# The bf16 and rounded copies of the keys taken from PSUM instead of SBUF

**Trace summary.** The page is one execution under the profiler, slowest core; times in us unless marked ns, Lnnn a source line. Parts: engine busy times, 40 slices in busy tenths (PEclk is TensorE's granted clock), DMA queues, the critical chain, the costliest instruction groups (busy, mean ns, idle before and its releaser), DMA issues. The chain is left out here.

```text
span 515.6 us, 13986 instructions; the slowest of 8 cores (504.5 to 515.6 us)
## 1 busy us (share of the span) xinstructions
PE 447.6 (87%) x5310; PEld 334.0 (65%) x5310; DVE 330.2 (64%) x978; ACT 303.0 (59%) x692; POOL 159.0 (31%) x153
## 2 busy tenths in 40 slices
PE   4877969999899989989898989899989578699996
PEld 4344647666576767767676768586656456577874
DVE  5868395776945785487738783778744303695663
ACT  1441565885666676568646764778757485463331
POOL 6536380261503422251407050522000040143510
PEclk9997897997899998999899989999988979899999
DMA  7959673374059004920275007700771950000000
GB/s 178 238 141 147 132 129 63 87 126 83 3 144 147 4 4 109 152 33 4 78 133 84 3 26 155 113 2 13 173 112 48 321 142 3 0 2 1 1 0 17
DMA packets 19274, 43.15 MB, mean 84 GB/s; under 512 B 4865, under 2 KB 6369, under 8 KB 19081
## 3 DMA queue, kind: packets, MB, share of 16 engines
q1 hardware_dynamic: 19209, 42.27, 40.6%
HBM read 32.04 MB, written 10.08 MB: 82 GB/s over the span
## 5 line engine op out<-in xcount | busy, mean ns | idle before, releaser
L658 ACT ACTIVATE probs<-scores 128x400 f32<-128x400 f32 (+1 forms) x384 | 177.3, 507 | 80.2 <-PE scores L1086 79.2
L998 PE MATMUL slot<-k_r,Qm 128*128 128x480 f32 (+1 forms) x312 | 139.9, 481 | 12.6 <-DVE mx L753 6.4
L1086 PE MATMUL scores<-Qp,Kp 99*128 99x200 bf16 (+1 forms) x768 | 124.4, 260 | 9.2 <-ACT probs L658 7.9
L753 DVE TENSOR_REDUCE mx<-slot 128x1 f32<-128x484 f32 x104 | 68.3, 657 | 73.3 <-PE slot L998 73.3
L1086 PEld LDWEIGHTS scores<-Qp,Kp 99*128 99x128 bf16 (+1 forms) x768 | 60.2, 104 | 55.4 <-issue 22.1
L1100 PE MATMUL o_ps<-probs,V 128*9 128x100 f32 (+1 forms) x3072 | 89.8, 260 | 2.5 <-issue 2.5
L1100 PEld LDWEIGHTS o_ps<-probs,V 128*9 128x9 f32 (+1 forms) x3072 | 64.8, 94 | 22.2 <-issue 8.8
L998 PEld LDWEIGHTS slot<-k_r,Qm 128*128 128x128 f32 x312 | 59.8, 200 | 24.6 <-DVE mx L753 10.1
L757 DVE CUSTOM_DVE_ANT_0 over<-slot,over 128x480 f32<-128x480 f32 x104 | 67.7, 651 | 6.2 <-PE slot L998 5.5
L638 ACT ACTIVATE over<-slot 128x480 f32<-128x480 f32 x104 | 60.1, 578 | 18.8 <-PE slot L998 18.6
L528 POOL TENSOR_TENSOR key_space<-key_space 128x480 f32<-128x480 f32 (+1 forms) x24 | 26.9, 1121 | 115.0 <-DVE key_space L741 109.3
(11 more groups left out here) (238 smaller groups left out, 632.6 us busy)
## 6 DMA issues: line engine op xcount, KB each, us to landing
kscr<-key_space SPq DMA_DIRECT2D x8, 1083.0 KB, 7.3
Kp<-kscr SPq DMA_DIRECT2D x8, 1083.0 KB
Kp<-kscr SPq DMA_DIRECT2D x8, 722.0 KB
expert_space<-in_f_wgu SPq DMA_DIRECT2D x1, 4096.0 KB, 17.6
Kp<-kscr SPq DMA_DIRECT2D x8, 361.0 KB
ctx<-in_ctxT SPq DMA_DIRECT2D x4, 541.5 KB, 15.2
expert_space<-in_f_w SPq DMA_DIRECT2D x1, 2048.0 KB, 21.2
Qp<-qscr SPq DMA_DIRECT2D x8, 150.0 KB
```

Source lines behind the costliest of these rows:

```text
L658: nc.scalar.activation(probs[0:w, n % NP_], scores[0:w, n % NE, 0:QW], ACT.Exp).then_inc(exped, 1)
L753: now_read(nc.vector.tensor_reduce(mx[:, 0, i:i + 1], src[:, 0:CUT[1]], AX.X, ALU.max), step, kind, n)
L998: last = nc.tensor.matmul(slot[:, 0:CUT[part + 1] - CUT[part]], rounded(Qm[:, j % 2, cols(i // NTH, P)]), rounded(k_r[:, j % 2, CUT[part]: ...
L1086: last = nc.tensor.matmul(scores[0:KW[n], unit % NE, cols(a, 2 * NQ)], Kp[0:ROWS + SH, nb, g, KS[n]:KS[n] + KW[n]], Qp[0:ROWS + SH, nb, co ...
```

**Starting point.**

- time of 3 runs, median: 516.77 us (515.17 to 517.99)
- span of the profiled execution, slowest core: 515.6 us (cores: 504.5 to 515.6)
- TensorE busy: 447.6 us (87%)
- VectorE busy: 330.2 us (64%), 978 instructions
- ScalarE busy: 303.0 us (59%)
- GpSimd busy: 159.0 us (31%)
- mean granted TensorE clock, core 0: 0.945

**Task.**

```python
B, Nq, D = 32, 100, 128          # queries
Nk, DC, H, hd = 1444, 96, 16, 8  # context rows, their width, heads
q = (layernorm(x) @ Wq + bq)     # 16 heads of 8
k = (ctx @ Wk + bk)
v = (ctx @ Wv + bv)
attn = softmax(q @ k.T * hd ** -0.5)
x = x + tanh(g_xattn[l]) * ((attn @ v) @ Wo + bo)
x = x + tanh(g_ffn[l]) * ffn[l](layernorm(x))   # l = 0: 16 experts with attention, l = 1: 8 experts, top 2
```

**Change tried.** VectorE's two operations on a third of the keys read the PSUM slot and add the bias themselves. They come at the place of the K user in VectorE's order (units 5, 6 and 10) in place of units of their own (6, 9 and 12), the bf16 copy first. VectorE waits for ScalarE's evacuation of the same third (`k_evac`), and the slot is now given back by VectorE's second operation, no longer by ScalarE. The semaphore `k_round` goes; who waited for it waits for the slot to be read.

```diff
-K_SPLIT_AT = (6, 9, 12)
...
-def key_split_at(step, i):
-    return K_SPLIT_AT[i] + (SECOND_LATER if step == STEPS[1] else 0)
...
                     if kind == "K":
                         if i == 0 and j >= 1:
                             act.wait_ge(k_split, NTH * j)
-                            act.wait_ge(k_round, NTH * j)
+                            wait_read(act, step - 1, "K", THIRD_OF[DIFF])
                         wait_full(act, step, kind, i)
-                        done = nc.scalar.activation(k32[:, CUT[i]:CUT[i + 1]], src[:, 0:CUT[i + 1] - CUT[i]],
-                                                    ACT.Identity, bias=bk_sb[:, j // B:j // B + 1])
+                        nc.scalar.activation(k32[:, CUT[i]:CUT[i + 1]], src[:, 0:CUT[i + 1] - CUT[i]],
+                                                    ACT.Identity, bias=bk_sb[:, j // B:j // B + 1]).then_inc(k_evac, 1)
+                        return
...
                 def high_keys(step, i):
                     j = prep(step)
-                    wait_read(dve, step, "K", i)
+                    dve.wait_ge(k_evac, NTH * j + i + 1)
                     if i == 0 and j >= 1:
                         dve.wait_ge(k_out, 16 * j)
-                    third = slice(CUT[i], CUT[i + 1])
+                    third, mine = slice(CUT[i], CUT[i + 1]), bk_sb[:, j // B:j // B + 1]
+                    src = slot_of(step, "K", i)[:, 0:CUT[i + 1] - CUT[i]]
+                    nc.vector.tensor_scalar(ks[:, 0, third], src, mine, None, ALU.add).then_inc(k_hi, 1)
                     if i == THIRD_OF[DIFF]:
-                        nc.vector.tensor_tensor(rounded(k_r[:, j % 2, third]), k32[:, third], k32[:, CUT[1]:CUT[2]],
-                                                ALU.subtract).then_inc(k_round, 1)
+                        last = nc.vector.scalar_tensor_tensor(rounded(k_r[:, j % 2, third]), src, mine, k32[:, CUT[1]:CUT[2]],
+                                                              ALU.add, ALU.subtract)
                     else:
-                        nc.vector.tensor_copy(rounded(k_r[:, j % 2, third]), k32[:, third]).then_inc(k_round, 1)
-                    nc.vector.tensor_copy(ks[:, 0, third], k32[:, third]).then_inc(k_hi, 1)
+                        last = nc.vector.tensor_scalar(rounded(k_r[:, j % 2, third]), src, mine, None, ALU.add)
+                    now_read(last, step, "K", i)
...
                     if kind in "MN":
                         maximum(step, kind, i)
+                    elif kind == "K":
+                        high_keys(step, i)
...
-                        for i in range(NTH):
-                            if s == key_split_at(step, i) and prep(step) is not None:
-                                high_keys(step, i)
...
                     elif kind in "MN":
                         part = THIRD_OF[i % NTH]
...
-                        pe.wait_ge(k_round, NTH * j + part + 1)
+                        wait_read(pe, j - 2, "K", part)
```

More of the change, by code:

```diff
@@ L371, in pipeline @@
         w_in, rows_in, experts_in, chain = sem("w_in"), sem("rows_in"), sem("experts_in"), sem("chain")
-        k_hi, k_round, k_res, k_split, k_out = (sem(n) for n in ("k_hi", "k_round", "k_res", "k_split", "k_out"))
+        k_hi, k_evac, k_res, k_split, k_out = (sem(n) for n in ("k_hi", "k_evac", "k_res", "k_split", "k_out"))
         qx_ok, q_split, q_out, qm_ok = (sem(n) for n in ("qx_ok", "q_split", "q_out", "qm_ok"))
```

**After the run.** Run time went up by 1.2%.

| | before | after |
|---|---|---|
| time, median | 517.38 us (4 runs, 515.17 to 518.31) | 522.52 us (4 runs, 522.2 to 524.87) |
| ratio to before | 1 | 1.0118, interval 1.0083 to 1.0153 |
| mean span of the 8 cores in the profile | 511.4 us | 515.4 us |
| mean granted TensorE clock of the cores | 0.947 | 0.942 |
| TensorE's waits, mean of the cores | 59.2 us | 60.7 us |

A forecast was written before the change was run, and what follows sets the result against it. The prediction took the kernel as bound by TensorE working through four rotating PSUM slots that VectorE and ScalarE give back. Terms of +1.1 us, twice +0.5 us and near zero summed to +2 us: 518.5 us, range 511 to 524.

The forecast's parts named there:

- the sum: Whole kernel: +1.1 us in the first step, +0.5 us in each of the next two, near zero later: +2 us.
- VectorE's work is a wash: VectorE's 48 operations on keys: 33 us before, 31 us after; thirds 0 and 1 grow, third 2 sheds.
- Exposed start: First step: evacuations lengthened by three thirds of 1.3 us end near 19.0, delaying the first product by about 1.1 us.
- The steady steps near zero: Six later steps: a bank held 0.7 to 1 us longer against about 1.2 us shed at third 2, net near zero.
- The held bank: PSUM slot of the keys: VectorE waits for ScalarE's 0.66 us, then takes 1.3 us more before the bank is free.
- The way out that I named: Third 2, steady steps: if its contended pair paces them, 6 x 1.2 us back, about 511 us; faster had chance 0.24.

**Why the prediction was right about the sign and wrong about the place.**

The main cause of the slower time: reading third 0 of the keys from PSUM makes the add of the heads, which follows on VectorE and reads two operands in SBUF, begin just behind the start of a GpSimd operation and take 1.24 us instead of 0.29, in five of the eight passes, in a chain for which TensorE waits. With the changed kernel left as it is and GpSimd alone made to start its split after that add, the add took 0.29 us again and the ratio to before went from 1.0118 to 0.9974 (517.77 us). With third 0 alone read from PSUM the whole loss is there (ratio 1.012), with third 0 alone left in SBUF none of it (0.9938). Whether the two longer copies of third 0 cost something of their own beside the collision is open: the intervals of 0.9974 (0.9949 to 0.9999) and 0.9938 (0.9913 to 0.9963) overlap.

- **Time.** I predicted 518.5 us within 511 to 524, equally likely the same or slower. It came out at 522.5 us: on the side that the sum pointed to and inside the range, but with three times the loss (5.1 us against the 1.7 us from the 516.8 us known then). That the side was right is in part luck: the sum had its loss at the start, and the measured one came from the steps that it put near zero.
- **VectorE's work is a wash: held, nearly.** I had the 48 copies at 33 us before and 31 after, at 0.65 us each from the reductions; they took 0.71 us each, 34.2 us. The contended operations did vanish: the subtraction of the last third went from 1.189 to 0.707 us. But much of that is the new place and not the reading of PSUM, for with all copies at the new place and read from SBUF it took 0.760 us; there the rounded copy of the second third was long instead, at 1.084 us.
- **Exposed start: the mechanism held, the gain of it for the sum didn't.** I charged 1.1 us for the first product of the maxima and 0.5 us for each of the next two steps. The first product came 1.5 us later on core 0. The keys of all three steps are made before the end of pass 0, and there the mean of the cores was 0.9 us later (104.7 us against 103.8), less than the cores of the kernel before differ among themselves (100.1 to 106.5 us). With GpSimd's later start this stretch took 106.0 us, and the kernel was fast all the same.
- **The steady steps near zero: the step that failed.** I set about 1 us of a bank held longer against 1.2 us shed at the last third, as if microseconds on VectorE were worth the same wherever they fall. From the end of pass 0 to the end of pass 5 the cores lost 3.3 us (260.5 to 263.8), most of the 4.0 us of the mean span. The thirds are not alike. With thirds 1 and 2 alone read from PSUM this stretch took 258.0 us, 2.5 us less than before, and the kernel 515.84 us, ratio 0.9938. With third 0 alone read from PSUM the stretch took 266.4 us and the kernel 525.22 us. What I hadn't looked at is what stands behind third 0 in VectorE's order: the heads, whose add then meets GpSimd.
- **The held bank: a wrong reason.** I made the later release of the slot a cost. With the copies at their new place and the slot held, but the keys read from SBUF, the kernel took 517.43 us, ratio 0.9972; with the place alone 519.52 us, ratio 1.0024. Neither can be told from the kernel before, and VectorE's wait for ScalarE is part of both. With the slot held for two copies of 0.71 us, and only GpSimd's start put off, the ratio was 0.9974.
- **The way out that I named.** I gave as the faster case that the contended operations of the last third pace the steady steps, for about 511 us. There is something in it: the change has a gain, and it shows at a ratio of 0.9938 once third 0 is left in SBUF. Third 0 ate it. Which of the long operations gives the gain is not shown; at the new place the long one is mostly the rounded copy of the second third.

The loss adds up in a second way, as an account and not as a proof. TensorE's waits rose by 1.5 us (59.2 to 60.7, mean of the cores), and the span times the share of clock not granted rose by 2.7 us (27.3 to 30.0), which together is 4.2 us to set against the 4.0 us of the mean span. On core 0 the clock was at 1.2 GHz for part of the 6 us that follow TensorE's stand before the transposes of the heads around 165 us (granted 0.72), and full there once five extra products a pass filled the stand. But that kernel still took 523.37 us, with the products' own time in it, so the lower clock wasn't shown to be worth its share.

Why a read of PSUM is longer, and why a small add is held up, both fit the Trainium skill. Its page "VectorE: DVE Perf Modes", section "Why PSUM operands drop a tier", says that VectorE's 2x mode with two ports needs both SBUF read ports, that PSUM has only one read port for it, and that fp32 from PSUM is therefore held to 1x. The trace agrees in so far as the copy went from 0.40 us uncontended to 0.71 us. Its page "SBUF — State Buffer", section "SBUF: two separate sides", says that VectorE and GpSimd share a port pair as an exclusive lock for a whole instruction, and that a VectorE instruction with two SBUF inputs takes part against a GpSimd one that reads SBUF. The trace agrees: the add of two SBUF operands that began 0.01 us after the start of a GpSimd operation of 1.10 us took 1.24 us; begun about 0.4 us before one ended it took 0.59; with GpSimd idle 0.29. The key copies that read PSUM took 0.71 us whether GpSimd was splitting or not.

**What to carry to other kernels.**

When a change makes an operation longer, look at what stands behind it in its engine's order and what runs beside that on the engine with which it contends: here 0.6 us more on third 0 cost over 1% through an untouched operation, and the reading of the other two thirds from PSUM cost nothing (ratio 0.9938). Compare the mean durations of all operations, also of those that the diff doesn't name; one that has tripled is the lead. Don't add up waits as if each were time: before the transposes of the heads they rose from 3.5 to 6.6 us when the copies alone changed their place, and the kernel's ratio was 1.0024. A semaphore that starts a long run on GpSimd can wait until the short VectorE operation behind it is through, if GpSimd has slack: that single wait was worth 1.4% here (ratio 1.0118 to 0.9974).

**What the runs showed of the hardware that I had not expected.**

- The cost of a contended operation depends on where it arrives. The same 100x128 add took 0.29, 0.59 or 1.24 us with GpSimd idle, in the last 0.4 us of an operation, or at the start of one. Back-to-back GpSimd operations of 1.10 us left it no gap: arriving 0.01 us behind the start of the second, it waited for all of it.
- VectorE's read of a PSUM bank of 128x480 fp32 with a bias took 0.71 us with either output type (bf16 or rounded), 0.06 us more than a reduction of the same bank (0.657 us).
- One slot of four given back only after both copies, 1.37 us or more behind ScalarE's evacuation, 24 times in the kernel, cost no time that could be seen once the heads add was out of GpSimd's way (517.77 us, ratio 0.9974).
- Five products of 128x112 before a wait brought the granted clock of the 6 us behind it from 0.72 to 1.00 on core 0 and shortened TensorE's waits by 5 us (60.7 to 55.7, mean of the cores), and the kernel's time didn't follow.
